# Two attentions on one core: the passage between them rearranged

## The edit

- GpSimd divides the query and key weights in turns 6 to 9 of the first attention, one group a turn, and no longer between the attentions. ScalarE and VectorE divide the value weights in turns 4 and 5. `wqk_hi` and `wv_hi` get memory of their own for that.
- `fg2` and the small constants are made in turns 3 and 4. The additions of `fg2` to x move from VectorE to GpSimd (`mlp_offset`).
- The first half's `norm4` and `z4T` go into the last turn. The four `hidden` products of that half are spread over the tail of the first attention.
- `z4T(1)` goes between the second and the third `mlp_out` of the first half; `z1T(0)` and `z1T(1)` go ahead of the last `hidden` product of the second half.
- The `mlp_out` products and residuals of the second half go into turns 0 to 2 of the second attention, and its token scales into GpSimd's turn 4.
- The PSUM banks of the MLP are given out anew, in part by half.

The diff, cut to its core (the bodies of `z4T`, `norm4`, `mlp_residual` and `mlp_offset` are those of before, taken apart into single steps, with `z4_ps` and `ff_ps` indexed by half):

```diff
# program(): memory
-        z4_ps, hid_ps, ff_ps = bank[0], [bank[2], bank[3], bank[4], bank[6]], [bank[5], bank[7]]
+        z4_ps = [bank[0], bank[7]]
+        hid_ps = [[bank[4], bank[2], bank[3], bank[0]], [bank[4], bank[2], bank[3], bank[5]]]
+        ff_ps = [[bank[5], bank[6]], [bank[4], bank[2]]]
...
# tensor engine
+                if t == B + 1:
+                    z4T(0)
...
+            def hidden(half, c):
+                if c == 0:
+                    pe.wait_ge(h4T_done, NG * (half + 1))
+                if half == 0:
+                    pe.wait_ge(exp_done, NG * (B - 1) + min(c + 2, NG))
+                elif c < NCH - 1:
+                    pe.wait_ge(hid_done, c + 1)
+                else:
+                    pe.wait_ge(ffg_done, NG - 1)
+                pe.matmul(hid_ps[half][c][:], fc1_w[:, c * P:(c + 1) * P], h4T[:], start=True, stop=True).then_inc(hid_ready, 1)
+            def mlp_out(half, i):
+                n = NG * half + i
+                if i == 0:
+                    pe.wait_ge(hid_done, NCH * (half + 1))
+                wait(pe, ffg_done, n - 1)
+                for c in range(NCH):
+                    mm = pe.matmul(ff_ps[half][i % 2][:, 0:C], hid[:, c, i * L:(i + 1) * L], fc2_w[:, c, :],
+                                   start=(c == 0), stop=(c == NCH - 1))
+                mm.then_inc(ff_ready, 1)
...
             probsT(last, 2)
             probsT(last, 3)
             proj(last - 2)
-            z4T(0)
             values(last)
+            hidden(0, 0)
             oT(last - 1)
-            for c in range(2):
-                hidden(0, c)
             tokens_first(last)
+            hidden(0, 1)
             proj(last - 1)
-            for c in range(2, NCH):
-                hidden(0, c)
             oT(last)
+            hidden(0, 2)
             proj(last)
-            mlp_out(0)
+            hidden(0, 3)
+            mlp_out(0, 0)
+            mlp_out(0, 1)
             z4T(1)
-            for c in range(NCH):
-                hidden(1, c)
+            mlp_out(0, 2)
+            mlp_out(0, 3)
+            hidden(1, 0)
+            hidden(1, 1)
+            hidden(1, 2)
             z1T(0)
             z1T(1)
-            mlp_out(1)
-
+            hidden(1, 3)
...
+                if n == 1:
+                    pe.wait_ge(ffg_done, NG)
...
+                if n == 0:
+                    pe.wait_ge(ffg_done, B)
...
+                if n < 2:
+                    mlp_out(1, 2 * n)
+                    mlp_out(1, 2 * n + 1)
...
# vector engine
+                if t == B + 1:
+                    norm4(0, 0, 2)
...
+                if t == B + 1:
+                    norm4(0, 2, NG)
...
+                if t == 5:
+                    dve.wait_ge(wv_split, 1)
+                    dve.tensor_tensor(wv_lo[:], wv[:], wv_hi[:].bitcast(F32), ALU.subtract).then_inc(wv_split, 1)
...
-            norm4(0)
-            save_pT3(B - 1)
-            gated(B - 3)
-            residual(B - 3)
-            save_ov(B - 1)
-            token_stats(B - 3)
-            output_scales(B - 1)
-            outputs(B - 1)
-            gated(B - 2)
-            residual(B - 2)
-            token_stats(B - 2)
-            gated(B - 1)
-            residual(B - 1)
-            token_stats(B - 1)
+            last = B - 1
+            save_pT3(last)
+            gated(last - 2)
+            residual(last - 2)
+            token_stats(last - 2)
+            save_ov(last)
+            output_scales(last)
+            outputs(last)
+            for b in range(last - 1, B):
+                gated(b)
+                residual(b)
+                token_stats(b)
             for b in range(NG, B):
                 token_moments(b, 1)
             variances(1, 1, EPS0)
-            dve.wait_ge(offsets_done, 2)
-            for b in range(NG):
-                dve.wait_ge(z4_done, b + 1)
-                dve.tensor_tensor(x[:, b, :], x[:, b, :], fg2[:, b, :], ALU.add).then_inc(xf_done, 1)
-            norm4(1)
-            for b in range(NG, B):
-                dve.wait_ge(z4_done, b + 1)
-                dve.tensor_tensor(x[:, b, :], x[:, b, :], fg2[:, b, :], ALU.add).then_inc(xf_done, 1)
-
-            dve.tensor_scalar(q_gain[:], col("qn_g"), float(HD1) ** -0.5, None, ALU.mult)
-            dve.tensor_scalar(q_bias[:], col("qn_b"), float(HD1) ** -0.5, None, ALU.mult).then_inc(consts_set, 1)
-            mlp_residual(0)
+            norm4(1, 0, NG)
+            for i in range(NG + 1):
+                mlp_residual(0, i)
             variances(0, 2, EPS1)
...
+                if n < 2:
+                    mlp_residual(1, 2 * n)
+                    mlp_residual(1, 2 * n + 1)
+                if n == 2:
+                    mlp_residual(1, NG)
+                    variances(1, 2, EPS1)
...
             dve.wait_ge(rstd_done, 4)
             norm1(0)
             norm1(1)
-            dve.wait_ge(wv_split, 1)
-            dve.tensor_tensor(wv_lo[:], wv[:], wv_hi[:].bitcast(F32), ALU.subtract).then_inc(wv_split, 1)
             split_h(0)
             split_h(1)
-            mlp_residual(1)
-            variances(1, 2, EPS1)
             for n in range(NT1 + O_LAG + 1):
...
# scalar engine
+            for t in range(B + 2):
+                turn0(t)
+                if t == 4:
+                    act.wait_ge(s_l1, 48)
+                    act.activation(wv_hi[:], wv[:], ACT.Copy).then_inc(wv_split, 1)
 
             evac_pT(B - 1, 2)
+            evac_h4T(0)
             act.activation(unused[:, 2:3], minus_half[:, 0:1], ACT.Gelu_apprx_tanh)
             evac_oT(B - 2)
-            evac_h4T(0)
+            gelu(0, 0)
             evac_oT(B - 1)
-            gelus(0)
+            for c in range(1, NCH):
+                gelu(0, c)
             evac_h4T(1)
-
-            act.wait_ge(s_l1, 48)
-            act.wait_ge(xb_done, B)
-            act.activation(wv_hi[:], wv[:], ACT.Copy).then_inc(wv_split, 1)
-            gelus(1)
+            for c in range(NCH - 1):
+                gelu(1, c)
             evac_h1T(0)
             evac_h1T(1)
+            gelu(1, NCH - 1)
             act.activation(unused[:, 3:4], minus_half[:, 0:1], ACT.Exp)
...
# gpsimd
-            for t in range(1, B + 1):
-                rope(t - 1)
+            def split(g):
+                pool.wait_ge(wqk_done, g + 1)
+                pool.tensor_copy(wqk_hi[:, g, :], wqk[:, g, :]).then_inc(wqk_hi_done, 1)
+                pool.wait_ge(wqk_hi_done, g + 1)
+                pool.tensor_tensor(wqk_lo[:, g, :], wqk[:, g, :], wqk_hi[:, g, :].bitcast(F32), ALU.subtract).then_inc(w_split, 1)
...
+            def mlp_offset(b):
+                pool.wait_ge(z4_done, b + 1)
+                pool.tensor_tensor(x[:, b, :], x[:, b, :], fg2[:, b, :], ALU.add).then_inc(xf_done, 1)
+            for t in range(1, B + 3):
+                if t == B + 1:
+                    token_scales(2, slice(0, NG))
+                if t <= B:
...
+                if t == 3:
+                    pool.tensor_tensor(fg2[:], gates[:, :, C:2 * C], bc(row("fc2_b"), [P, B, C], 1), ALU.mult).then_inc(offsets_done, 1)
                 if 3 <= t:
                     offset(t - 3)
+                if t == 4:
...
+                if 6 <= t < 6 + NG:
+                    split(t - 6)
                 if 5 <= t < 5 + NG:
                     centre(t - 5)
-            offset(B - 2)
-            offset(B - 1)
-
...
-            token_scales(2, slice(0, NG))
-            pool.tensor_tensor(fg2[:], gates[:, :, C:2 * C], bc(row("fc2_b"), [P, B, C], 1), ALU.mult).then_inc(offsets_done, 1)
...
-            pool.wait_ge(wqk_done, NG)
-            pool.wait_ge(s_ready, PAIRS * B)
-            for half in range(2):
-                for g in range(2 * half, 2 * half + 2):
-                    pool.tensor_copy(wqk_hi[:, g, :], wqk[:, g, :]).then_inc(wqk_hi_done, 1)
-                    pool.wait_ge(wqk_hi_done, g + 1)
-                    pool.tensor_tensor(wqk_lo[:, g, :], wqk[:, g, :], wqk_hi[:, g, :].bitcast(F32), ALU.subtract).then_inc(w_split, 1)
-                token_scales(3 + half, slice(NG * (1 - half), NG * (2 - half)))
-            token_scales(5, slice(NG, B))
+            pool.wait_ge(offsets_done, 2)
+            for b in range(NG):
+                mlp_offset(b)
+            token_scales(3, slice(NG, B))
+            token_scales(4, slice(0, NG))
+            for b in range(NG, B):
+                mlp_offset(b)
...
                 if 0 <= n - 1 < NT1:
                     head_scales(*group(n - 1))
+                if n == 4:
+                    token_scales(5, slice(NG, B))
```

More of the change, by code:

```diff
@@ L168, in program @@
         prior_b, ids_b, zero = sb("prior_b", [2, B * E], BF16), sb("ids_b", [B, 2], BF16), sb("zero", [C])
+        wqk_hi, wv_hi = sb("wqk_hi", [NG, 2 * HG * HD1], F32R), sb("wv_hi", [NG, HG * HD1], F32R)
         with ExitStack() as whole:
@@ L183, in program @@
         wqk_lo, wv_lo = sb("wqk_lo", [NG, 2 * HG * HD1], F32R), sb("wv_lo", [NG, HG * HD1], F32R)
```

(99 more changed lines are left out.)

## The program it belongs to

```python
# layer 0: 16 heads of 8, rotary positions, modulation by the condition
h = _ln(x) * (1.0 + s1) + sh1
q, k, v = split(h @ qkv_w.T + qkv_b);  q, k = rope(q), rope(k)
o = softmax(q @ k.T / sqrt(8)) @ v
x = x + (o @ proj_w.T + proj_b) * g1
h2 = _ln(x) * (1.0 + s2) + sh2
x = x + (gelu(h2 @ fc1_w.T + fc1_b) @ fc2_w.T + fc2_b) * g2
# layer 1: 16 heads of 64, queries and keys normalised per head
h = _ln(x, ln1_g, ln1_b) + shift
q, k, v = split(h @ Wqkv.T);  q, k = _ln(q, qn_g, qn_b), _ln(k, kn_g, kn_b)
x = x + (softmax(q @ k.T / sqrt(64)) @ v) @ Wout.T
# then: gates, the 128 best tokens of each of 8 experts, their MLPs, added back
```

## Baseline

| what | value |
|---|---|
| median of 3 runs | 324.71 us (324.46 to 326.35) |
| the profiled execution's own time | 322.74 us |
| its span in the trace | 320.9 us |
| busy share: TensorE, VectorE, ScalarE, GpSimd | 79%, 70%, 62%, 50% |
| chain that ended last: TensorE, VectorE, issue | 59%, 18%, 10% |
| 20 to 70 us (first attention): busy TensorE, VectorE, ScalarE, GpSimd | 45.1, 37.6, 37.7, 20.6 of 50 us |
| 90 to 120 us (passage): the same | 19.5, 17.3, 11.9, 5.7 of 30 us |
| 150 to 250 us (second attention): the same | 99.3, 86.3, 84.9, 67.5 of 100 us |

### Profiler output for the unedited kernel

The page is one execution under the profiler, slowest core; times in us unless marked ns, Lnnn a source line. Parts: engine busy times, 40 slices in busy tenths (PEclk is TensorE's granted clock), DMA queues, the critical chain, the costliest instruction groups (busy, mean ns, idle before and its releaser), DMA issues.

```text
span 320.9 us, 6480 instructions
## 1 busy us (share of the span) xinstructions
PE 253.4 (79%) x2120; PEld 200.3 (62%) x2120; DVE 224.9 (70%) x689; ACT 198.9 (62%) x581; POOL 159.9 (50%) x163
## 2 busy tenths in 40 slices
PE   1879999998673786679999999999999946449910
PEld 1546666666542564568888888888887823249910
DVE  4363788888948565788988989898886178794310
ACT  3036788888823354678888888888887525416700
POOL 0423234447905105567777667776774172063771
PEclk9995999999999798999999999999999987857975
DMA  7992000000200000000000000000000022011334
GB/s 242 412 431 94 3 3 0 2 2 2 68 0 0 2 0 0 0 3 1 2 2 0 3 1 2 2 0 2 2 3 0 3 66 69 2 36 28 33 33 74
DMA packets 7904, 13.07 MB, mean 41 GB/s; under 512 B 704, under 2 KB 6208, under 8 KB 7488
## 3 DMA queue, kind: packets, MB, share of 16 engines
q1 hardware_dynamic: 6320, 11.06, 9.3%
q0 software_dynamic: 1552, 1.61, 3.4%
HBM read 10.54 MB, written 2.65 MB: 41 GB/s over the span
## 4 chain that ended last, share of the span: by engine, by line
PE 59%; DVE 18%; issue 10%; ACT 4%; POOL 3%; DMA 3%; SPq 0%; POOLq 0%; ACTq 0%; DVEq 0%
PE high L538 6%; PE pair L506 6%; PE low L527 5%; PE high L496 5%; PE high L514 4%; PE high L342 3%; DVE neg_max L716 3%; PE high L639 3%; DVE hits L1020 3%; PE pair L331 2%; PE low L311 2%; PE low L473 2%; PE low L471 2%; PE low L472 2%; POOL head_rstd L1352 2%
## 5 line engine op out<-in xcount | busy, mean ns | idle before, releaser
L1352 POOL TENSOR_TENSOR head_rstd<-head_var,minus_half 128x8 f32<-128x8 f32 x32 | 52.4, 1637 | 15.9 <-DVE head_var L906 15.9
L1358 POOL TENSOR_TENSOR prob<-prob,rinv 128x512 f32<-128x512 f32 x32 | 33.3, 1040 | 26.9 <-DVE rinv L931 26.9
L1192 ACT ACTIVATE prob<-pair,neg_max 128x128 f32<-128x128 f32 x128 | 36.4, 374 | 2.7 <-DVE neg_max L895 2.6
L895 DVE TENSOR_REDUCE neg_max<-pair 128x4 f32<-128x512 f32 x32 | 22.1, 691 | 12.9 <-PE pair L506 12.3
L1094 ACT ACTIVATE prob<-pair,neg_max 128x128 f32<-128x128 f32 x88 | 25.1, 389 | 9.0 <-DVE neg_max L716 9.0
L496 PE MATMUL high<-const_sb,qkn 128*128 128x128 f32 x128 | 20.2, 281 | 7.9 <-DVE qkn L912 7.9
L1287 POOL TENSOR_TENSOR rope_a<-qk,const_sb 128x256 f32<-128x256 f32 x8 | 5.8, 729 | 39.6 <-DVE qk L701 39.6
L1324 POOL TENSOR_TENSOR rstd<-var_eps,minus_half 128x4 f32<-128x4 f32 (+1 forms) x5 | 5.7, 1138 | 37.4 <-DVE var_eps L762 29.8
L1184 ACT ACTIVATE qkT<-high,q_bias,q_gain 128x256 f32<-128x256 f32 x32 | 18.1, 564 | 8.8 <-DVE qkT L919 8.6
L506 PE MATMUL pair<-qkT 64*128 64x128 f32 x256 | 22.9, 297 | 0.4 <-ACT prob L1192 0.3
L925 DVE TENSOR_REDUCE rsum<-prob 128x4 f32<-128x512 f32 x32 | 21.7, 677 | 2.2 <-ACT prob L1192 2.2
(11 more groups left out here) (238 smaller groups left out, 725.4 us busy)
## 6 DMA issues: line engine op xcount, KB each, us to landing
fc1s_sb<-in_fc1s SPq DMA_DIRECT2D x1, 2048.0 KB, 14.4
fc2s_sb<-in_fc2s SPq DMA_DIRECT2D x1, 2048.0 KB, 18.5
wqk_sb<-in_wqk SPq DMA_DIRECT2D x1, 1024.0 KB, 8.1
tokens<-zx SPq DMA_DIRECT2D x1, 544.0 KB, 3.4
x_sb<-in_x SPq DMA_DIRECT2D x1, 512.0 KB, 4.2
fc_w_sb<-in_fc_w SPq DMA_DIRECT2D x2, 256.0 KB, 6.0
wv_sb<-in_wv SPq DMA_DIRECT2D x1, 512.0 KB, 8.9
wout_sb<-in_wout SPq DMA_DIRECT2D x1, 512.0 KB, 10.0
```

Source lines behind the costliest of these rows:

```text
L895: dve.tensor_reduce(neg_max[:, g, :].rearrange("p (a i) -> p a i", a=2), s1_pair, AX, ALU.max, negate=True).then_inc(max1_done, 1)
L1192: ex = act.activation(prob[:, g, (2 * i + a) * L:(2 * i + a + 1) * L], s1_ps[a][:, i * L:(i + 1) * L], ACT.Exp, bias=neg_max[:, g, 2 * a + ...
L1352: pool.tensor_tensor(head_rstd[:], head_var[:], minus_half[:], ALU.pow).then_inc(hrstd_done, 1)
L1358: pool.tensor_tensor(p, p, bc(rinv[:, g, :], [P, HG, L], 2), ALU.mult).then_inc(normed1, 1)
```

## Expected

The prediction took the order of each engine's list, with no engine full between the attentions, to set the time. Savings of 12 us less 2 and 1.5 us given back left 8.5 us: 316.2 us, between 312.5 and 320.0.

## On the chip

Faster: a run takes 3.5% less time than it did.

The changed kernel takes 313.48 us (median of 4 runs, 312.68 to 314.50); the kernel before took 325.53 us beside it (4 runs, 324.46 to 326.52). The ratio is 0.9648, with a 95% interval from 0.9606 to 0.9690: 3.5% or about 12 us faster. The profiled execution took 314.24 us, with a span of 312.1 us. In what follows z is the normalised token block of one sequence, made by VectorE and transposed by TensorE; `high`, `low` and `pair` are banks of PSUM.

The account below looks back on a forecast made before the run.

Parts of the forecast that it names:

- The order of the lists: Between the attentions no engine is full; list order sets the time, and nearly all of a shortening reaches the end.
- First saving: Second half's four z, freed of GpSimd, cost 1.4 us and transposes may follow at once: about 6.5 us saved.
- Second saving: From those transposes to the second attention's first product, 11.3 us becomes near 7.5 us: about 3.5 us saved.
- Third saving: The first half starts a turn earlier, estimated to save 2 us.
- Given back: Second pair of output products unhidden in turns 0 and 1, 2 us; GpSimd's division and early z4T in first attention, 1.5 us.
- that leaves 8.5 us: Net shortening of the whole kernel: savings of 12 us less the 2 us and 1.5 us given back.
- The feared way to the other side: First attention bound by VectorE and GpSimd: eight turns lengthen over 1 us each, mixed turns add 5 us; about 327 us.

## Looking back

### Why the change made the kernel faster, and where the prediction's sum went wrong

The kernel went from 325.53 to 313.48 us because the passage between the two attentions became shorter: in the traces, the time from the last qkv product to the z transposes of the MLP's second half fell from 37.8 to 27.3 us (7.3 us of it because the transposes now start 1.2 us after the first z begins and not 8.4 us), and the rest of the kernel changed by 2.4 us at most (z are the normalised tokens that VectorE makes and TensorE transposes). Two parts carry most of it, shown by doing them alone on the kernel before. With the second half's z transposes ahead of the first half's third output product the kernel took 322.21 us (ratio 0.987); with the weight divisions moved into the first attention it took 319.65 us (0.979); with both it took 316.11 us (0.970), 9.5 us of the 12. The other 2.5 us belong to the earlier first half, with its hidden products spread over the tail, and to the second half's output products woven into the second attention. Put back ahead of it, those made the kernel 315.78 us, on an interval that overlaps with the whole change's; the traces make the weaving worth about 2 us. The early first half was not tried alone.

Point by point:

- *The order of the lists, and not an engine, bounds the passage, and a shortening there reaches the end.* This held. From the second normalised group of queries and keys on, the last group follows after 114.34 us before and 114.36 us after: nothing of the gain is given back there. It holds for equal clocks alone: in the second trace of the kernel before it was 115.98 us, and 117.30 us with the divisions moved alone, where TensorE ran at 1.2 GHz for most of 121 to 131 us.
- *First saving, 6.5 us: fast z, and transposes right behind them.* From the first z to the transposes it was 8.43 us and is 1.17 us, 7.3 us saved. The estimate of 1.4 us for four z was 1.12 us. GpSimd at work beside it was indeed what made a z cost 892 ns on average: with GpSimd's division put back in the changed kernel, the four took 3.85 us again. The Trainium skill, "SBUF — State Buffer", section "Who interferes with whom", says that VectorE's two-port forms and GpSimd use one pair of memory ports and that whichever comes second waits for the whole instruction; the traces agree, with 1.1 us for four z where GpSimd was idle and 3.85 us for four beside its division.
- *Second saving, 3.5 us from the transposes to the first product.* It was 3.3 us (11.2 to 7.9 us), but little of it is left further on: up to the second normalised group the stretch is 18.9 us before and 19.1 us after, as the first turns took it back. 1.15 us of that is TensorE's low clock: with GpSimd's division put back in the changed kernel the same stretch ran at full clock and took 18.0 us, so 0.9 us of the saving stays. With the second half's output products put back ahead of the second attention it was 21.6 us, 1.6 us of them at the low clock.
- *Third saving, 2 us for the early first half.* From the last qkv to the second half's first z it was 29.4 us and is 26.2 us: 3.2 us, of which 2.8 us lie between the last `values` products and those z. There the chain before held ScalarE's evacuation of the first half's `h4T` (1.51 us) and four hidden products in two pairs (2.0 and 1.7 us); now that evacuation is done before the last `values` products end, and the chain holds three hidden products one at a time (1.05, 0.86 and 0.86 us). The faster z of the first half, worth 1.7 us with the divisions moved alone, hardly counted: GpSimd's last division group runs in the last turn beside them, where two z took 1.71 us, and 0.59 us once it was taken out.
- *Given back, 2 us in the turns, as the second pair of output products is not hidden, and 1.5 us in the first attention, for GpSimd's division and the early transposes.* The turns gave back 3.5 us: the first product to the first group grew from 4.4 to 5.7 us, the first group to the second from 3.2 to 5.5 us. The next fence shows what holds the first of the two, a table load that had no term; of the second, 1.15 us is the low clock (4.35 us without it). In the first attention the reason given was wrong. It gave back 1.1 us for the value weights, which had no term, and nothing for GpSimd's division: 0.9 us of the turn with VectorE's subtraction was already lost at 60.7 us, ahead of GpSimd's first division at 61.0 us, and the next turn, which carries a division whole, kept its 8.06 us. The last turn with its early transposes came out 0.4 us shorter. Another 1.3 us of the first attention is TensorE at 1.2 GHz for longer (to 37 us and not to 33 us), seen as well (1.9 us, to 38 us) in a kernel whose first attention was untouched.

The chain of waits of the changed kernel, up to the first normalised group (start, length, what):

```profile
108.61 0.63 ACT hid L1167
...
109.31 1.28 ACT L1189
...
110.80 0.49 ACT sq L1195
...
111.32 0.70 DVE sumsq L919
...
112.30 1.66 POOL head_rstd L1385
...
113.98 0.70 DVE qkn L931
```

The last GELU and ScalarE's table load (1.28 us, L1189) stand between the first product and its square now, since `gelu(1, 3)` goes behind both `evac_h1T`. And in turn 5 of the first attention the chain runs through the value weights' subtraction:

```profile
55.39 0.60 DVE wsum L789
...
56.11 0.83 DVE wv_lo L838
```

The step that fell short is the sum, "that leaves 8.5 us": 12.05 us were measured, 1 us above the lower end of the range. The terms, as the two first traces have them, do give the 8.8 us between their spans, to rounding (7.3 + 3.3 + 3.2 - 3.5 - 2.4, and 1.0 us less behind the last group). That this lies so near 8.5 us is in part luck: the savings came to 13.8 us for 12, what was given back to 6.0 us for 3.5, partly for other reasons, and the 1.0 us had no term. The rest of the 12.05 us lies in which executions were traced: 322.74 us is 2.8 us under its kernel's median and 314.24 us is 0.8 us over its own.

What the sum lacked is for the most part TensorE's clock. The trace of before that it was worked out from was the kernel's quickest execution (322.74 us, where 32 others of the same kernel lay between 323.45 and 328.32 us). A second trace of the unchanged kernel was 3.5 us longer, all but 0.2 us of it behind 108 us. In both TensorE had stood idle for 3.8 us and then ran at 1.2 GHz; in the first it was back at 2.4 GHz at 108 us, in the second only at 114 us, and the same two hidden products took 1.98 us and 3.51 us. Why it came back sooner in one of them stays open. Against the second trace the changed kernel is 12.3 us shorter, near the measured gain. With the passage filled, TensorE ran at a granted clock of 1.00 from 99 to 113 us. Moving the divisions alone shows this within one pair of traces: the wait ahead of the third output product fell from 3.76 to 1.02 us and the pair of products from 3.55 to 2.05 us. The Trainium skill, "TensorE: Matmul & The Clock Gate", section "What's actually happening", says that the slow clock is the default and activity releases it; these rows agree. How much of the 12 us is clock and how much is order can't be told to the microsecond: one traced execution of the changed kernel stands against two of the kernel before, and low stretches came at other places too.

The feared way to the other side, a first attention bound by VectorE and GpSimd so that eight turns lengthen by 1 us each, did not come: the turn that carried a whole division of GpSimd's kept its 8.06 us, and one turn took 9.0 us in place of 8.1, for VectorE's subtraction.

### What to carry to other kernels

When stages are woven together, count one term for each place at which an engine is freed of its neighbour, and look at the products behind every long idle wait: in a passage where TensorE idles, a shorter wait can be paid twice, once as a wait and once as a full clock. It need not be: in the changed kernel with GpSimd's division put back, a wait of 2.82 us was followed by products at full clock, and with the divisions moved alone the low clock came later, at 121 to 131 us, and cost 2.1 us there. Two changes that shorten the same stretch can come to less than their sum (moved transposes 4.5 us alone, moved divisions 5.9 us alone, 8.6 us together), so price them together. Before a trace is used for a sum, hold its own time against the median of the timed runs: here it lay 1.7 us under the lowest of them (322.74 against 324.46 us), and the sum inherited that.

### What the runs showed of the hardware

- The same kernel, unchanged, ran between 323.45 and 328.32 us, with mean granted clocks from 0.924 down to 0.881; the four executions at 0.881 took 327.89 to 328.32 us. The mean clock does not order them all: executions at 0.918 took 323.45 and 326.28 us. Between two traces of it nearly all of the 3.5 us lay where TensorE ran at 1.2 GHz, at 104 to 108 and 125 to 129 us in the one, at 104 to 114 and 128 to 135 us in the other.
- A GpSimd copy (0.61 us) and subtraction (1.26 us) of 128x512 elements, back to back, made four normalisations (`tensor_scalar`) of 128x128 float32 elements on VectorE take 3.85 us in place of 1.12 us, as long as the two pairs of GpSimd instructions together (3.7 us). GpSimd's instructions kept their lengths. The same GpSimd work beside the body of a turn of the first attention left the turn at 8.06 us.
